# A language tower on one core: the order of two layers where they meet, the spread of the weight preparation, an input maximum over TensorE, a table load moved, and a last stage shared out anew

## What was changed

Five edits. `both_layers` cuts steps of the attention and hidden stages into parts and interleaves them, and hidden steps 3 to 19 are written out instead of partly looped. The preparation of the gated weights is spread over hidden steps 4 to 13 in halves. The input maximum goes through a diagonal matrix and one TensorE multiplication by ones; the GpSimd reduction stays but nobody reads it. A one-column Silu is put ahead of the wait for the input scale. In the down stage ACT does the subtraction for half of the columns, DVE adds the residual, GpSimd does nothing, the first batch's products go tile by tile behind the pieces, and the last batch is finished in halves.

```diff
+        ALL = "all"
         def both_layers(eng, attention, hidden):
             head, pairs = 5, 5
             steps(eng, head + 2 * pairs, head, pairs, attention)
-            for layer, t in ((attention, B - 1), (attention, B), (hidden, 0), (attention, B + 1), (hidden, 1),
-                             (attention, B + 2), (attention, B + 3)):
-                layer(t, t % 2)
-            for t in range(2, 7):
-                hidden(t, t % 2)
-            with eng.Fori(0, 4) as r:
-                for u in range(2):
-                    hidden(r * 2 + (7 + u), (7 + u) % 2)
-            for t in range(B - 1, B + 4):
+            for layer, t, part in ((attention, B - 1, ALL), (attention, B, ALL), (hidden, 0, ALL), (attention, B + 1, ALL),
+                                   (hidden, 1, "turn"), (attention, B + 2, "first"), (hidden, 1, "up"),
+                                   (attention, B + 2, "product"), (hidden, 2, "up"), (hidden, 2, "turn"),
+                                   (attention, B + 2, "back"), (hidden, 2, "down"), (attention, B + 2, "out"),
+                                   (attention, B + 3, ALL)):
+                layer(t, t % 2, part)
+            for t in range(3, B + 4):
                 hidden(t, t % 2)
...
+        HALVED = PW // 2
...
 # TensorE, ahead of the gated stage
-            pe.wait_ge(sem("scale_ready"), 1)
+            pe.wait_ge(sem("amax_diag"), 1)
+            pe.matmul(bank1[3][:, 256:256 + P], ones_mat, diag[:, 0, :], start=True, stop=True).then_inc(sem("amax_mm"), 1)
+            pe.wait_ge(sem("input_scale"), 1)
...
 # TensorE, down stage
+                    if isinstance(t, int) and t == 0:
                         for i in range(IC):
+                            after(pe, "pq", (min((i + 1) * BT, PW) - 1) // PIECE + 1)
+                            for k in range(BK):
+                                mm = product(i, k, i == 0 and k % (BK // 2) == 0, i == IC - 1 and k % (BK // 2) == 1)
+                        mm.then_inc(sem("down2_mm"), 1)
+                    else:
+                        after(pe, "pq", s + PIECES)
+                        after(pe, "pq_low", s)
+                        after(pe, "o_mul", s - 1)
+                        for k in range(BK):
+                            for i in range(IC):
+                                mm = product(i, k, i == 0, i == IC - 1)
+                            if isinstance(t, int) and t == NB - 1 and k == BK // 2 - 1:
+                                mm.then_inc(sem("down2_half"), 1)
+                        mm.then_inc(sem("down2_mm"), 1)
...
 # ACT
-            act.wait_ge(sem("scale_ready"), 1)
+            A(qs[:, 12:13], cols[:, 4:5], ACT.Silu)
+            act.wait_ge(sem("input_scale"), 1)
...
                 elif live(t, NB):
                     after(act, "pq_sub", t - 1 + (PIECES - 1))
+                    after(act, "pq_whole", t - 2)
                     A(pr[u], work[:, ds(t * PW, PW)], ACT.Identity, scale=qs[:, 5:6], bias=cols[:, 6:7]
                       ).then_inc(sem("pr"), 1)
+                    after(act, "pr", t + 1 + (PIECES - 1))
+                    after(act, "down2_mm", t - 1)
+                    A(pq[u][:, 0:HALVED], pr[u][:, 0:HALVED], ACT.Identity, bias=small[:, 62:63]
+                      ).then_inc(sem("pq_whole"), 1)
...
 # DVE: one step's share of the gated weights, hidden steps 4 to 13
+            def prepare_gated(t):
+                half = IC // 2
+                if t == 4:
+                    dve.wait_ge(sem("gated_in"), 7 * 16)
+                    named(dve.tensor_copy(identb[:, :], ident[:, :]), "weights_int")
+                    row_max(wg_raw, swg, 0, half)
+                if t == 5:
+                    row_max(wg_raw, swg, half, IC)
+                    row_scales(swg, 0)
+                if t == 6:
+                    row_max(wu_raw, swu, 0, half)
+                if t == 7:
+                    row_max(wu_raw, swu, half, IC)
+                    row_scales(swu, IC)
+                    dve.wait_ge(sem("rows_scaled"), 1)
+                    integers(wg_raw, wq_b, 0, half)
...
+                if t == 13:
+                    for c in range(DC):
+                        ins = TS(diag[:, c, :], ident[:, :], swd[:, c:c + 1], None, ALU.mult)
+                    named(ins, "weights_int")
...
 # DVE, input maximum
             dve.wait_ge(sem("amax"), B)
-            link_reduce = dve.tensor_reduce(qs[:, 0:1], amax[:, :], AX.X, ALU.max)
-            named(link_reduce, "amax_all")
-            dve.wait_ge(sem("gmax"), 1)
+            named(dve.tensor_reduce(qs[:, 0:1], amax[:, :], AX.X, ALU.max), "amax_all")
+            dve.wait_ge(sem("swd_mm"), 1)
+            named(TS(diag[:, 0, :], ident[:, :], qs[:, 0:1], None, ALU.mult), "amax_diag")
+            dve.wait_ge(sem("amax_mm"), 1)
+            link(dve.tensor_reduce(qs[:, 1:2], bank1[3][:, 256:256 + P], AX.X, ALU.max))
             link(TT(qs[:, 2:3], qs[:, 1:2], small[:, SIG:SIG + 1], ALU.mult))
-            link(dve.reciprocal(qs[:, 4:5], qs[:, 2:3]))
+            named(dve.reciprocal(qs[:, 4:5], qs[:, 2:3]), "input_scale")
...
 # DVE, second maximum and down stage
+            named(dve.reciprocal(qs[:, 5:6], qs[:, 8:9]), "down_scale")
             dve.wait_ge(sem("act_weights"), 1)
             link(TS(orow[:, :], swd_r[:, :], qs[:, 8:9], None, ALU.mult))
-            named(dve.reciprocal(qs[:, 5:6], qs[:, 8:9]), "down_scale")
...
-                    TS(pq[u], pr[u], -ROUND, QMAX, ALU.add, ALU.min).then_inc(sem("pq_sub"), 1)
+                    TS(pq[u][:, HALVED:PW], pr[u][:, HALVED:PW], -ROUND, QMAX, ALU.add, ALU.min).then_inc(sem("pq_sub"), 1)
                     after(dve, "pq_sub", t + 1 + more)
-                    TS(pq[u], pq[u], -QMAX - 1.0, None, ALU.max).then_inc(sem("pq"), 1)
+                    TS(pq[u][:, HALVED:PW], pq[u][:, HALVED:PW], -QMAX - 1.0, None, ALU.max).then_inc(sem("pq_low"), 1)
+                    after(dve, "pq_whole", t)
+                    TS(pq[u][:, 0:HALVED], pq[u][:, 0:HALVED], QMAX, -QMAX - 1.0, ALU.min, ALU.max).then_inc(sem("pq"), 1)
                 if live(s, NB):
                     after(dve, f"out_stored{w}", landed(s - 2, w, 1))
+                if live(s, NB) and not (isinstance(t, int) and t == NB):
+                    after(dve, "down2_mm", s + 1)
+                    o = o_sb[w].rearrange("p k d -> p (k d)")
+                    TT(o_sb[w], bank2[w][:, :].rearrange("p (k d) -> p k d", k=BK), rows(orow[:, :], BK), ALU.mult
+                       ).then_inc(sem("o_mul"), 1)
+                    after(dve, "o_mul", s + 1)
+                    TT(o, o, h_all[:, ds(s * (BK * D), BK * D)], ALU.add).then_inc(sem("out_ready"), 1)
...
 # GpSimd
-            pool.partition_all_reduce(qs[:, 1:2], qs[:, 0:1], P, ABSMAX).then_inc(sem("gmax"), 1)
+            pool.partition_all_reduce(qs[:, 11:12], qs[:, 0:1], P, ABSMAX).then_inc(sem("reduce_ready"), 1)
...
-            def down_pool(t, u):
-                s = t
-                if live(s, NB):
-                    after(pool, "o_mul", 2 * s + 2)
-                    ov = o_sb[u].rearrange("p k d -> p (k d)")
-                    pool.tensor_tensor(ov, ov, h_all[:, ds(t * (BK * D), BK * D)], ALU.add).then_inc(sem("out_ready"), 1)
-            steps(pool, NB - 1, 3, 2, down_pool)
```

More of the change, by code:

```diff
@@ L360, in token_dma, with attention_dma @@
                                  ).then_inc(sem(f"tok_in{u}"), 16)
-            def attention_dma(t, u):
+            def attention_dma(t, u, part=ALL):
+                if part not in (ALL, "first"):
+                    return
                 token_dma(t + 1, (u + 1) % 2)
@@ L367, in attention_dma, with hidden_dma @@
                     load(w2_raw, w2T.rearrange("(c p) n -> p c n", p=P), "hidden_in")
-            def hidden_dma(t, u):
+            def hidden_dma(t, u, part=ALL):
+                if part not in (ALL, "turn"):
+                    return
                 if live(t, B):
@@ L449, in feature_ones, with attention_pe @@
                               start=True, stop=False)
-            def attention_pe(t, u):
+            def attention_pe(t, u, part=ALL):
                 w = (u + 1) % 2
                 s = t - 3
-                if live(s, B):
+                if live(s, B) and part in (ALL, "first"):
                     after(pe, "kvT", s + 1)
@@ L497, in attention_pe @@
                 s = t - 3
-                if live(s, B):
+                if live(s, B) and part in (ALL, "product"):
                     after(pe, "kv_lo", s + 1)
@@ L528, in attention_pe @@
                 s = t - 3
-                if live(s, B):
+                if live(s, B) and part in (ALL, "back"):
                     dst = job_bank(t, u, "aT")
@@ L565, in attention_pe @@
                 s = t - 3
-                if live(s, B):
+                if live(s, B) and part in (ALL, "out"):
                     dst = job_bank(t, u, "out")
@@ L594, in hidden_pe @@
                 s = t
```

(48 more changed lines are left out.)

56 lines of the change are left out of this document (39 added, 17 removed).

## The program it belongs to

```python
h = embed(x)                                       # 16 rows of 256 tokens, width 256
h = h + attention_layer(layernorm(h))              # attention, layernorm x2, MLP 256 -> 1024 -> 256 (gelu), layernorm
def _act_fake_quant(x, clip):                      # ONE scale for the whole tensor
    scale = sigmoid(clip) * max(abs(x)) / 127
    return clip(round(x / scale), -128, 127) * scale
def _weight_fake_quant(w):                         # one scale for each row
    scale = max(abs(w), axis=1, keepdims=True) / 127
    return clip(round(w / scale), -128, 127) * scale
xq = _act_fake_quant(layernorm(h), clip_x)
p  = silu(xq @ wq(w_gate).T) * (xq @ wq(w_up).T)   # 4096 x 704
h  = h + _act_fake_quant(p, clip_down) @ wq(w_down).T
```

## Baseline

| what | us |
|---|---|
| median of three runs | 637.49 |
| the profiled execution: its own time | 637.83 |
| its span | 636.0 |
| TensorE busy / DVE busy / ACT busy / GpSimd busy | 491.2 / 503.2 / 368.4 / 297.4 |
| from 40 to 300: TensorE busy, DVE busy | 218.8, 198.1 |
| from 336 to 391 (hidden steps with weight preparation), 55 long: TensorE busy, DVE busy | 44.9, 46.3 |
| from 402 to 413 (a hidden step without it), 11 long: TensorE busy, DVE busy | 11.0, 10.1 |
| from 506 to 516: TensorE busy, granted clock | 1.0, 0.50 |
| table load of ACT at 517.18, before the first silu | 1.28 |
| `down_scale`'s reciprocal starts at, first scaling of ACT starts at | 581.44, 581.64 |
| first products of the down stage: first and last start of a batch's 24 | 586.29, 591.3 |
| starts of DVE's two multiplications by `orow`, batches 2 to 7 | 597.05, 603.41, 609.12, 614.82, 620.49, 626.91 |
| the two multiplications of one batch together | 1.27 |
| end of the last DVE addition | 633.40 |

### Profiler output for the unedited kernel

One profiled execution on the slowest core, in us unless ns is written; L12 is line 12 of the kernel. 1 busy time (PEld: TensorE's weight loads), 2 busy tenths in 40 slices (PEclk: granted clock), 3 DMA queues, 4 the chain that ended last, 5 costly groups with the idle time before them and its releaser, 6 DMA issues.

```text
span 636.0 us, 15764 instructions
## 1 busy us (share of the span) xinstructions
PE 491.2 (77%) x5930; PEld 380.1 (60%) x5930; DVE 503.2 (79%) x1067; ACT 368.4 (58%) x565; POOL 297.4 (47%) x254
## 2 busy tenths in 40 slices
PE   0075898888888888875797799999999168783876
PEld 0054776777777777664687688898988023331433
DVE  8846887888888887674468889989998649997896
ACT  1436877777667777565435574464643258766630
POOL 2010466666666666562544446555565312210463
PEclk9997999999999999778799899999999669997797
DMA  5240000000000100000040000000000000000123
GB/s 137 57 161 18 19 24 25 21 20 17 16 16 16 49 0 3 1 19 18 1 162 19 18 34 18 26 24 16 33 2 2 1 1 0 0 0 2 59 73 132
DMA packets 17450, 19.99 MB, mean 31 GB/s; under 512 B 2389, under 2 KB 14466, under 8 KB 17410
## 3 DMA queue, kind: packets, MB, share of 16 engines
q1 hardware_dynamic: 17410, 19.46, 9.5%
HBM read 11.05 MB, written 4.21 MB: 24 GB/s over the span
## 4 chain that ended last, share of the span: by engine, by line
DVE 31%; PE 30%; issue 16%; ACT 12%; POOL 8%; DVEq 1%; DMA 1%; SPq 0%; ACTq 0%; POOLq 0%
PE bank L408 20%; DVE work L1048 6%; PE bank L689 3%; POOL rstd L1378 3%; PE bank L668 3%; DVE work L1311 3%; ACT work L807 3%; POOL work L1400 2%; DVE stats L1072 2%; POOL work L1397 2%; DVE work L1092 1%; DVE work L1065 1%; ACT work L752 1%; ACT work L835 1%; DVE pmax L1293 1%
## 5 line engine op out<-in xcount | busy, mean ns | idle before, releaser
L1378 POOL TENSOR_TENSOR rstd<-veps,mhalf 128x2 f32<-128x2 f32 x64 | 45.2, 714 | 114.6 <-DVE veps L1136 56.7
L408 PE MATMUL bank<-work,hid_w 128*128 128x256 f16 x768 | 88.3, 276 | 10.1 <-DVE work L1247 10.1
L1048 DVE SCALAR_TENSOR_TENSOR work<-work,bank 128x1024 f32<-128x1024 f32 x64 | 77.7, 1216 | 13.8 <-ACT work L733 12.8
L408 PEld LDWEIGHTS bank<-work,hid_w 128*128 128x128 f16 x768 | 75.8, 99 | 20.8 <-DVE work L1247 8.1
L835 ACT ACTIVATE work<-bank,b_c 128x256 f32<-128x256 f32 x128 | 51.8, 468 | 61.9 <-PE bank L408 61.9
L408 PE MATMUL bank<-hid_w,work 128*128 128x256 f16 x768 | 86.3, 273 | 0.0
L408 PEld LDWEIGHTS bank<-hid_w,work 128*128 128x128 f16 x768 | 75.2, 98 | 8.5
L408 PE MATMUL bank<-work,wqkv_hl 128*128 128x256 f16 x384 | 50.3, 284 | 14.7 <-DVE work L1092 14.7
L1174 DVE TENSOR_TENSOR work<-work 128x1024 f16<-128x1024 f32 x32 | 40.9, 1278 | 24.9 <-ACT work L840 24.8
L408 PEld LDWEIGHTS bank<-work,wqkv_hl 128*128 128x128 f16 x384 | 37.9, 102 | 21.9 <-DVE work L1092 16.0
L689 PE MATMUL bank<-wdT,x_all 128*128 128x256 bf16 x192 | 36.4, 332 | 17.9 <-DVE x_all L1338 10.0
(11 more groups left out here) (204 smaller groups left out, 1187.2 us busy)
## 6 DMA issues: line engine op xcount, KB each, us to landing
work<-x_all SPq DMA_DIRECT2D x16, 256.0 KB, 2.3
out_h<-x_all SPq DMA_DIRECT2D x7, 512.0 KB, 2.9
tokb<-in_x SPq DMA_DIRECT2D x16, 128.0 KB
tokb<-in_x SPq DMA_DIRECT2D x16, 122.0 KB
x_all<-in_w1T SPq DMA_DIRECT2D x1, 1024.0 KB, 5.1
x_all<-in_w2T SPq DMA_DIRECT2D x1, 1024.0 KB, 7.6
h_all<-in_wqkvT SPq DMA_DIRECT2D x1, 768.0 KB, 7.4
work<-in_w_down SPq DMA_DIRECT2D x1, 704.0 KB, 7.9
```

The source lines that it names most:

```text
L408: mm = pe.matmul(dst, lhs[a], rhs[b], start=first and n == 0, stop=last and n == 2)
L1048: STT(out=f, in0=f, scalar=1.0, in1=bank2[k][:, :], op0=ALU.min, op1=ALU.max).then_inc(sem(name), 1)
L1378: pool.tensor_tensor(rstd[:, (n - 1) % 2, :], veps[:, (n - 1) % 2, :], mhalf[:, :], ALU.pow).then_inc(sem(f"rstd{n}"), 1)
```

## Measured

Change in run time: -5.2%.

The kernel after takes 603.86 us (median of four runs, 602.29 to 606.30) against 637.48 beside it: the ratio is 0.9476, with a 95% interval of 0.9454 to 0.9498. The profiled execution took 603.89 us, with a span of 602.1 against 636.0. One execution differs from the next by 4.0 us in the kernel after (602.29 to 606.30) and by up to 6.6 in seven runs of the kernel before (634.28 to 640.85), so smaller effects are read from the length of a stage and not from a median. A stage has its scatter too. Five of the profiled kernels of this document are the same up to the input maximum and reached it at 485.5 to 488.3; five are the same from there to the second maximum and took 72.7 to 73.5 for it. The kernel before was profiled once.

What follows compares the result with a forecast made beforehand. Each stage had its own limit: TensorE waits at the joint and in the hidden stage, the chain behind the maximum, DVE in the down stage. Savings of 29 us gave 608; 1.5 held back made 609.5 us, between 603 and 618.

Steps and rivals of the forecast that it cites:

- The forecast by stage: Savings of 14 us up to the input maximum, 4.2 from there to the second maximum, 11 in the down stage.
- The joint of the layers: Where attention and hidden stage meet: products of hidden slices 0 and 1 fill TensorE's waits; 7 us off.
- TensorE's holes of 6.6 and some 4 us: At the joint: TensorE stood 6.6 us behind the kv table's low half, some 4 behind the last slice's other steps.
- The weight preparation: Hidden steps 3 to 6: DVE's extra work made TensorE wait 10.1 us; spread over ten steps, 7 us off.
- The input maximum over TensorE: From maximum to first scaling: 5.3 us becomes five short operations of about 1.6 us; 3.7 us off.
- The table load: Behind the input maximum: 1.28 us load leaves the path, but TensorE at half clock limits next; 0.5 us off.
- The down stage: DVE-bound period of 5.7 us falls to near 4.3; six periods save some 8 us, 11 off with the ends.
- The forecast that the clip takes longer beside GpSimd: Down stage, kernel before: DVE's clip takes 2.91 us beside GpSimd and 0.89 without.
- The rival, 641 us: DVE without slack delays TensorE a microsecond in ten hidden steps, down clock stays 1.2 GHz, joint bad; slower, chance 0.02.

## Review

### Why the kernel became faster by more than forecast

The forecast was 609.5 us, between 603 and 618; 603.86 was measured. The main cause is that TensorE no longer stands still where the two layers meet and in the hidden stage behind: of 33.9 us saved in the profiled execution 20.0 lie ahead of the input maximum (17.6 to 20.3 over five executions with the same program up to there), where attention's tail and the weight preparation had held it up; its waits there went from 22.7 to 7.4 us. Another 13.2 us come from the down stage, and only 0.7 from the stage between the two maxima. The forecast by stage was 14, 11 and 4.2, so its sum came as near as it did partly by luck: 3.5 us too many between the maxima stand against 6.0 and 2.2 too few on either side.

**The joint of the layers, forecast 7 us, was 10.** The step was that products of the hidden slices fill TensorE's holes of 6.6 and some 4 us. That is what happened; the 7 taken of these 10.6 had no reason from the trace. With whole steps at the joint put back alone, the kernel took 614.3 us against 603.86, TensorE's waits of 6.6, 2.3 and 2.3 us were back, and its granted clock from 300 to 310 was 0.50 again instead of 1.00.

**The weight preparation, forecast 7 us, is worth 9 to 15, and its mechanism was named only in part.** The forecast took DVE's extra work in a step as what held TensorE, and feared that DVE, busy 10.1 of 11 us, would have no room. It fitted (DVE was busy 51.7 of the 55 us from 336 to 391). What the forecast left out is ACT, which stood still for 19.6 us in the kernel before, for the reciprocals that DVE makes in the same step, while the gelu of the next slice was queued behind that. With the reciprocals a step ahead ACT waits 0 us for them. With the old preparation put back alone, the kernel took 619.1 us: ACT waited 24.6 us for the reciprocals, TensorE waited 11.8 us for the low half of its next input, in one piece up to 6.95, and the granted clock then was 0.79 in the stretch from 340 to 350. Smaller pieces and earlier reciprocals came in one edit, so how much each is worth stays open; in the new order ACT still scales a whole weight in one step, and TensorE's waits there are 0.9 us at most. The edits are not additive: without the new joint the preparation moves the input maximum by 9.3 us, with it by 15.2.

**The input maximum over TensorE, forecast 3.7 us, brought nothing.** The chain itself got 3.25 us shorter (2.24 us to the first scaling against 5.49), 2.9 of them by the multiplication and the rest because ACT now waits for the reciprocal alone. This step of the forecast failed in what it left out: the GpSimd reduction that nobody reads was kept, and the forecast put it at nothing. GpSimd came back to its elementwise work only 7.3 us after that reduction ended, DVE waited 3.56 us for its first subtraction, and the stage between the maxima shrank by 0.7 us in all. With GpSimd's reduction used for the maximum again, that stage took 73.1 us, inside the 72.7 to 73.5 of five kernels with TensorE's maximum; with the unread reduction moved behind GpSimd's last subtraction, 71.2. Before the change the same pause lay hidden, as the first scaling came 5.5 us after the maximum and GpSimd had 6.96 us until its data were ready. In the Trainium skill, the page "GPSIMD Engine Reference", section 2.1 Instruction dispatch, states that the first call to freshly loaded code on GpSimd pays about 6 us that no instruction shows; the trace agrees in size for the way in (5.8 us idle before the first reduction, put down to issue, and 0.14 us from its data to the second), though it does not show what fills them. The pause on the way back, 6.5 to 7.3 us in five kernels, is a second cost.

**The table load, forecast 0.5 us.** Its 1.28 us left the path, and from the first scaling to the first product on DVE 7.48 us pass against 7.87: 0.4. TensorE at half clock was next (granted clock 0.53 from 480 to 500), as forecast.

**The down stage, forecast 11 us, was 13.2.** The limit was named rightly: DVE before, DVE and ACT together after, at 4.3 us a batch. The term that was too small is the old period: 5.7 us was taken for it, but two of six periods were 6.4 us, in which TensorE's products ran at half clock and DVE waited 0.6 us for them; the average was 5.93 against 4.27 after, so six periods gave 10.0 us and not 8. Both halves of the edit are needed: with GpSimd adding the residual again the kernel took 611.05 us, with ACT's share given back to DVE 610.9. The forecast that the clip takes longer beside GpSimd (2.9 against 0.89 us) had the right size too. With GpSimd adding, a clip of 1408 columns that met the addition took 2.57 us and ended 0.38 us after it, in five batches alike, and the next clip took 0.51. The clip does not run slowly, it waits for the addition to end. By the Trainium skill, page "SBUF — State Buffer", section "SBUF: two separate sides", GpSimd and, in its two-port modes, DVE share a pair of ports under an exclusive lock that the instruction which starts first holds to its end; the trace agrees for these clips.

**The rival, 641 us,** in which DVE has no slack left and TensorE stays at half clock in the down stage, did not come: in the hidden stage TensorE waited three times for the low half of its next input, 0.9 us at most and 2.0 in all, and in the down stage its granted clock was 1.00 from 568 to 598.

### What to carry to other kernels

When an engine's queue holds side work that needs a result of another engine from the same pipeline step, look at the idle time before that side work and not only at its busy time, and at what is queued behind it; then make its input a step earlier. A helper instruction that is "off the path" still has a place in its engine's queue; ask what that engine must do next, and when. And where two edits remove waits of the same engine, measure them together and apart, as the sum of the single gains can be far from the gain of both (here 14 us against 20).

### What the runs showed of the hardware

After a partition reduction GpSimd's next elementwise instruction ran 7.34 us later in the kernel after, although its data were ready 3.3 us after the reduction; in the four other kernels with the unread reduction in its place it ran 6.50 to 7.14 us later, and with GpSimd's own input maximum 6.98 us later, 0.6 us after its data. In the kernel before it ran 6.96 us later and 0.1 us after its data, so the pause shows only where the data are ready earlier. Without a reduction ahead of it, it ran 0.1 us after its data.

Before the first reduction lay 5.7 to 6.2 us of idle time in all eight kernels, counted from GpSimd's last elementwise instruction; where the reduction followed the input maximum, it began 3.8 to 4.3 us after its data were there. With the reduction moved behind the gated stage, its data long ready, the idle time was 5.78 us as well. The second reduction began 0.14 us after its data in the kernel after, although a whole stage of elementwise work lay between the two.

A clip of DVE (two-byte values, SBUF to SBUF) that started during an addition of GpSimd ended 0.38 or 0.39 us after the addition in five batches, and its record shows the wait as duration: 2.57 us where the same clip alone takes 0.53.
